# Implied semaphore waits left out, and the order of two remaining waits changed, in a four-layer float32 kernel

**Profile.** One profiled execution on the slowest core, in us unless ns is written; L12 is line 12 of the kernel. 1 busy time (PEld: TensorE's weight loads), 2 busy tenths in 40 slices (PEclk: granted clock), 3 DMA queues, 4 the chain that ended last, 5 costly groups with the idle time before them and its releaser, 6 DMA issues.

```text
span 83.0 us, 1743 instructions
## 1 busy us (share of the span) xinstructions
PE 72.5 (87%) x563; PEld 54.1 (65%) x563; DVE 58.0 (70%) x210; ACT 48.7 (59%) x133; POOL 30.5 (37%) x62
## 2 busy tenths in 40 slices
PE   4997999999999996939898999999998679788960
PEld 1344889856889775727564755998997368546840
DVE  1346797897668739776768342799999877898540
ACT  4300488368842708394967398997797653717530
POOL 7802190004952374000000030388778821164500
PEclk9999999999999999999999999999999999999999
DMA  1989600000000000000000000000000000000003
GB/s 24 242 279 402 266 13 0 0 8 0 4 0 0 0 0 0 8 4 0 0 0 0 8 0 0 0 0 0 0 8 8 0 0 0 0 0 0 0 0 126
DMA packets 1304, 2.91 MB, mean 35 GB/s; under 512 B 144, under 2 KB 784, under 8 KB 1296
## 3 DMA queue, kind: packets, MB, share of 16 engines
q1 hardware_dynamic: 1152, 2.68, 9.5%
q10 hardware_dynamic: 144, 0.13, 0.5%
HBM read 2.55 MB, written 0.26 MB: 34 GB/s over the span
## 4 chain that ended last, share of the span: by engine, by line
PE 57%; DVE 19%; POOL 8%; ACT 7%; issue 6%; POOLq 0%; ACTq 0%; DVEq 0%
PE bank L1149 6%; POOL vacc L269 5%; DVE nmx L760 4%; PE bank L926 4%; PE bank L1188 4%; DVE kacc L805 3%; POOL rs L221 3%; PE bank L1341 2%; PE bank L1176 2%; PE bank L1086 2%; DVE st L530 2%; ACT vprod L415 2%; PE bank L1000 2%; PE bank L1028 2%; DVE pairmax L755 2%
## 5 line engine op out<-in xcount | busy, mean ns | idle before, releaser
L221 POOL TENSOR_TENSOR rs<-ve,mhalf 128x2 f32<-128x2 f32 x8 | 5.6, 697 | 23.8 <-DVE ve L537 23.7
L269 POOL TENSOR_TENSOR vacc<-vacc,vprod 128x240 f32<-128x240 f32 (+1 forms) x16 | 10.7, 667 | 5.6 <-ACT vprod L415 3.8
L379 ACT ACTIVATE pT<-bank 128x512 f32<-128x512 f32 x16 | 8.5, 600 | 1.7 <-PE bank L1176 1.3
L1256 PE MATMUL bank<-convw,fsh 128*128 128x128 f32 x72 | 9.3, 276 | 0.0
L760 DVE TENSOR_REDUCE nmx<-bank 128x2 f32<-128x512 f32 x10 | 6.4, 688 | 3.5 <-PE bank L1149 3.5
L1256 PEld LDWEIGHTS bank<-convw,fsh 128*128 128x128 f32 x72 | 8.7, 191 | 0.1
L415 ACT ACTIVATE vprod<-bank,wc 128x256 f32<-128x256 f32 x16 | 6.6, 491 | 0.0
L240 POOL TENSOR_TENSOR convw<-wgc,tapw 128x128 f32<-128x128 f32 x9 | 3.8, 459 | 7.3 <-DVE wgc L707 7.3
L926 PE MATMUL bank<-warm 128*128 128x512 bf16 x13 | 5.4, 573 | 1.2 <-DVE warm L539 1.2
L805 DVE SCALAR_TENSOR_TENSOR kacc<-bank,wc,kacc 128x240 f32<-128x240 f32 (+1 forms) x16 | 6.3, 446 | 0.0
L1149 PE MATMUL bank<-km,qm 32*128 32x256 f32 x64 | 4.6, 400 | 0.0
(11 more groups left out here) (215 smaller groups left out, 187.3 us busy)
## 6 DMA issues: line engine op xcount, KB each, us to landing
wc<-in_pack_c SPq DMA_DIRECT2D x1, 649.0 KB, 7.8
wb<-in_pack_b SPq DMA_DIRECT2D x1, 612.0 KB, 6.7
tapw<-in_taps SPq DMA_DIRECT2D x1, 576.0 KB, 8.7
wa<-in_pack_a SPq DMA_DIRECT2D x1, 320.0 KB, 4.4
out<-y SPq DMA_DIRECT2D x2, 128.0 KB, 1.7
x<-in_x ACTq DMA_DIRECT2D x1, 128.0 KB, 2.9
x<-in_x SPq DMA_DIRECT2D x1, 128.0 KB, 2.7
wa<-in_pack_a SPq DMA_DIRECT2D x1, 72.5 KB, 2.6
```

The costliest lines, as they stand in the source:

```text
L221: nc.gpsimd.tensor_tensor(dst, src, mhalf[:, 0:width], ALU.pow).then_inc(done, 1)
L269: nc.gpsimd.tensor_add(vacc[b][:, oy, ox], vacc[b][:, oy, ox], vprod[n - 1][b][:, iy, ix]).then_inc(s[f"vsum_d{b}"], 1)
L379: nc.scalar.activation(pT2[u % PT2_RING][:, :, :], tiles(bank[SCORE_T_BANKS[u % HG]]), ACT.Exp).then_inc(s["e2_d"], 1)
L1256: product = nc.tensor.matmul(LA[b][:, j * C:(j + 1) * C], fsh[dx][b][:, row:row + H // NT, :].rearrange("p h w -> p (h w)"), convw[:, 3 * ...
```

**Timings so far.**

- time, 3 runs: 84.77, 84.9, 84.9 us (median 84.9)
- profiled execution: 85.11 us, span 83.0 us
- granted TensorE clock: full in all 40 slices
- TensorE products busy: 72.5 us (87% of the span), 563 instructions
- TensorE weight loads busy: 54.1 us (65%)
- VectorE busy: 58.0 us (70%), 210 instructions
- ScalarE busy: 48.7 us (59%), 133 instructions
- GpSimd busy: 30.5 us (37%)
- chain that ended last: PE 57%, DVE 19%, POOL 8%, ACT 7%, issue 6%

**Reference program.**

```python
def _L0_conv_ref(x, gamma, beta, wq, bq, wk, bk, wv, bv, wp, bp):   # group norm, 1-head attention over positions
    hn = _group_norm(x, gamma, beta).reshape(b, c, hw)
...
    attn = jax.nn.softmax(jnp.einsum('bci,bcj->bij', q, k) * scale, axis=-1)
    hattn = jnp.einsum('bcj,bij->bci', v, attn)
    out = jnp.einsum('oc,bcn->bon', wp, hattn) + bp[None, :, None]
    return out.reshape(b, c, h, w) + x

def _L1_conv_ref(x, Wq, bq, Wk, bk, Wv, bv, gamma_pam, gamma_cam):  # attention over positions, then over channels
    energy = jnp.einsum('bdi,bdj->bij', q, k)
    att = jax.nn.softmax(energy, axis=-1)
...
    pam = gamma_pam[0] * pout.reshape(b, c, h, w) + x
    cen = jnp.einsum('bci,bdi->bcd', pf, pf)
    catt = jax.nn.softmax(jnp.max(cen, axis=-1, keepdims=True) - cen, axis=-1)
    cout = jnp.einsum('bcd,bdn->bcn', catt, pf)
    return gamma_cam[0] * cout.reshape(b, c, h, w) + pam

def _L2_conv_ref(hidden_states, Wq, Wk, Wv, Wout, bout):            # 8 heads of 16, fixed embedding joined to q and k inputs
    scores = jnp.einsum('bhqd,bhkd->bhqk', q, k) * scale
    attn = jax.nn.softmax(scores, axis=-1)
    o = jnp.einsum('bhqk,bhkd->bhqd', attn, v)
...
    return o + hidden_states

def _L3_conv_ref(x, ...):                                           # linear attention block
    f = chan_ln(x, norm_g)
    q = dwconv3x3(conv1x1(f, q_w), q_dw)                            # k and v the same
    q = jax.nn.softmax(q, axis=-1) * scale
    k = jax.nn.softmax(k, axis=-2)
    ctx = jnp.einsum('bnd,bne->bde', k, v)
    out = jax.nn.silu(jnp.einsum('bnd,bde->bne', q, ctx))
    x = chan_ln(conv1x1(out, out_w), out_norm_g) + x
    hdn = jax.nn.gelu(conv1x1(chan_ln(x, ff_g1), ff_w1), approximate=False)
    return conv1x1(chan_ln(hdn, ff_g2), ff_w2) + x
```

**Change tried.** In each engine's program a wait is left out where another wait already guarantees it: an earlier wait of the same engine, or one whose signal can only have come after the event in question. 80 lines with a wait go and 27 are written anew, most of these a kept wait under a condition (the first batch item or the first tile alone). [...] No operation, no buffer and no order of stages changes. The diff, cut to the stages of the chain; in the others waits are dropped in the same way:

```diff
...
             def head_maxes(g, first, last):
...
                     grp = NG * b + g
-                    dve.wait_ge(s["cleared"], CLEARED_NMX)
-                    if b:
-                        dve.wait_ge(s["nT2_p"], grp - NG + 1)
                     for i in range(first, last):
                         u = grp * HG + i
-                        dve.wait_ge(s["s2_p"], u + 1)
                         col = QUAD * i + SHIFT_ROW[g]
                         if i in PAIRED.get(grp, ()):
                             dve.wait_ge(s["ex2_d"], 2 * (grp - 1) + i - HG + 3)
...
                         else:
+                            dve.wait_ge(s["s2_p"], u + 1)
...
             def head_excess(g, i):
...
                     act.wait_ge(s["s2_p"], grp * HG + i + 1)
-                    act.wait_ge(s["max2_d"], HG * grp)
...
             def group_scores(grp):
...
                 if grp == 0:
                     pe.wait_ge(s["x2_d"], NB)
                     pe.wait_ge(s["outwg_w"], 1)
-                else:
-                    pe.wait_ge(s["max2_d"], HG * grp)
                 if grp >= 3:
                     pe.wait_ge(s["oe2_d"], grp - 2)
-                pe.wait_ge(s["q2_d"], NG * b + g + 1)
-                pe.wait_ge(s["k2_d"], NG * b + g + 1)
                 if grp in PAIRED:
                     pe.wait_ge(s["kd2_d"], grp)
...
             def head_exp(u):
                 act.wait_ge(s["st2_p"], u + 1)
-                if u >= PT2_RING:
-                    act.wait_ge(s["pv2_p"], (u - PT2_RING) // HG + 1)
                 nc.scalar.activation(pT2[u % PT2_RING][:, :, :], tiles(bank[SCORE_T_BANKS[u % HG]]), ACT.Exp).then_inc(s["e2_d"], 1)
...
             def x1_sum(b):
-                for t in range(NT):
-                    dve.wait_ge(s[f"pv0_p{t}"], b + 1)
+                dve.wait_ge(s[f"pv0_p{NT - 1}"], b + 1)
                 dve.wait_ge(s["rb0_d"], b + 1)
                 nc.vector.tensor_mul(t0[b][:, :], bank[4 * b + 2][:, 0:N], rb0[b][:, :]).then_inc(s["vec"], 1)
                 vec_done("n0")
                 dve.wait_ge(s["vec"], vec_at("n0", b + 1))
-                dve.wait_ge(s["vec"], vec_at("xb0", b + 1))
                 nc.vector.tensor_add(x1[b][:, :], t0[b][:, :], xb0[b][:, :]).then_inc(s["x1_d"], 1)
...
             def k_taps(first, last):
                 def stage(b):
-                    dve.wait_ge(s["k1x1_p"], b + 1)
+                    if first == 0:
+                        dve.wait_ge(s["k1x1_p"], b + 1)
                     k1x1 = LD[b][:, 0:N].rearrange("p (h w) -> p h w", h=H)
                     for n in range(first, last):
                         dy, dx = CENTRE_FIRST[n]
                         (oy, ox), (iy, ix) = shifted(dy, dx)
-                        if n == 1:
-                            dve.wait_ge(s["cleared"], CLEARED_NMX + b + 1)
                         if n >= 2:
                             dve.wait_ge(s["vec"], vec_at(f"ktap{b}", n - 1))
...
             def k_max(b):
-                for n in (TAPS - 1, TAPS):
-                    dve.wait_ge(s["vec"], vec_at(f"ktap{b}", n))
+                dve.wait_ge(s["vec"], vec_at(f"ktap{b}", TAPS))
                 nc.vector.tensor_tensor_reduce(kc[b][:, :], kacc[b][:, 0, :, :].rearrange("p h w -> p (h w)"),
                                                kacc[b][:, 1, :, :].rearrange("p h w -> p (h w)"), -1.0, 3.0e38,
...
             def v0_product(b):
-                pe.wait_ge(s["wpv_w"], 1)
-                pe.wait_ge(s["hn0_d"], b + 1)
                 for t in range(NT):
                     last = nc.tensor.matmul(bank[4 * b + 2][:, t * C:(t + 1) * C], hn0[b][:, t * 128:(t + 1) * 128], wpvT[:, :],
...
             def scores0(t):
                 def stage(b):
-                    pe.wait_ge(s["q0_d"], b + 1)
-                    pe.wait_ge(s["k0_d"], b + 1)
-                    pe.wait_ge(s["wpv_w"], 2)
+                    if t == 0:
+                        pe.wait_ge(s["k0_d"], b + 1)
+                        pe.wait_ge(s["q0_d"], b + 1)
                     nc.tensor.matmul(bank[4 * b + SCORE0[t]][:, 0:N], q0[b][:, t * 128:(t + 1) * 128], k0[b][:, :],
                                      start=True, stop=True).then_inc(s[f"s0_p{t}"], 1)
...
             def qk1_product(b):
-                pe.wait_ge(s["prep_w"], PREP_WQK)
                 pe.wait_ge(s["x1_d"], b + 1)
+                if b == 0:
+                    pe.wait_ge(s["prep_w"], PREP_WQK)
                 nc.tensor.matmul(bank[4 * b][:, 0:N], wqk[:, :, :, :].rearrange("p n t r -> p (n t r)"), x1[b][:, :], start=True, stop=True).then_inc(s["qk1_p"], 1)
...
             def xb1_transposes(b):
-                pe.wait_ge(s["q1_d"], b + 1)
-                pe.wait_ge(s["k1_d"], b + 1)
-                pe.wait_ge(s["xb1_d"], b + 1)
+                if b == 0:
+                    pe.wait_ge(s["xb1_d"], NB)
                 for t in range(NT):
                     last = nc.tensor.transpose(bank[4 * b][:, t * C:(t + 1) * C], xb1[b][:, t * 128:(t + 1) * 128], ident)
...
             def p1_transposes(t):
                 def stage(b):
-                    pe.wait_ge(s["xb1T_d"], b + 1)
-                    for i in range(t + 1):
-                        pe.wait_ge(s[f"e1_d{i}"], b + 1)
+                    pe.wait_ge(s[f"e1_d{t}"], b + 1)
                     prob_transposes(bank[4 * b + PROB_T1[t]], p1[b], t, s[f"t1_p{t}"])
                 return stage
...
             def mix1(t):
                 def stage(b):
-                    pe.wait_ge(s["v1_d"], b + 1)
                     pe.wait_ge(s[f"pT1_d{t}"], b + 1)
+                    if t == 0:
+                        pe.wait_ge(s["v1_d"], b + 1)
                     for i in range(NT):
                         last = nc.tensor.matmul(bank[4 * b + PAM[t]][:, 0:C], pT1[b][:, i, t * 128:(t + 1) * 128], v1[b][:, i, :],
...
             def energy(b):
-                for t in range(NT):
-                    pe.wait_ge(s[f"pamT_d{t}"], b + 1)
+                pe.wait_ge(s[f"pamT_d{NT - 1}"], b + 1)
                 for t in range(NT):
                     last = nc.tensor.matmul(bank[4 * b + 1][:, 0:C], pamT[b][:, t, :], pamT[b][:, t, :],
...
             def group_mix(grp):
                 b, g = divmod(grp, NG)
-                pe.wait_ge(s["e2_d"], HG * (grp + 1))
-                pe.wait_ge(s["v2_d"], NG * (b + 1))
-                pe.wait_ge(s["max2_d"], min(HG * (grp + 2) + 1, NB * NG * HG))
+                if b:
+                    pe.wait_ge(s["e2_d"], HG * (grp + 1))
+                else:
+                    pe.wait_ge(s["max2_d"], HG * (grp + 2) + 1)
                 for kt in range(NT):
                     for i in range(HG):
...
             def k_1x1(b):
+                if b == 0:
+                    pe.wait_ge(s["on2_d"], NG + 1)
                 pe.wait_ge(s["f_d"], b + 1)
-                pe.wait_ge(s["on2_d"], NG + 1 + b)
                 nc.tensor.matmul(LD[b][:, 0:N], wgc[:, 0:C], fsh[1][b][:, 1:H + 1, :].rearrange("p h w -> p (h w)"),
                                  start=True, stop=True).then_inc(s["k1x1_p"], 1)
...
             def ff_product(b):
                 pe.wait_ge(s["hT_d"], b + 1)
-                pe.wait_ge(s["ffc_w"], 3)
                 for t in range(NT):
                     for j in range(2):
...
```

More of the change, by code:

```diff
@@ L315, in k1_evac @@
                 act.wait_ge(s["qk1_p"], b + 1)
-                act.wait_ge(s["bqk_w"], NT)
                 nc.scalar.activation(k1[b][0:NT * QUAD, :], bank[4 * b][NT * QUAD:2 * NT * QUAD, 0:N], ACT.Identity,
@@ L360, in v2_evac @@
                 act.wait_ge(s["v2_p"], b + 1)
-                act.wait_ge(s["cleared"], CLEARED_V2)
                 heads = tiles(bank[b], 4)[:, 0:NT, :].rearrange("p t (i e d) -> p t i e d", i=HG, e=NG)
@@ L369, in k2_evac @@
                 act.wait_ge(s["k2_p"], b + 1)
-                act.wait_ge(s["mask_d"], 2 + NG)
+                if b == 0:
+                    act.wait_ge(s["mask_d"], 2 + NG)
                 for g in range(NG):
@@ L401, in f_evac @@
                 act.wait_ge(s["ft_p"], b + 1)
-                act.wait_ge(s["cleared"], CLEARED_F)
                 nc.scalar.activation(fsh[1][b][:, 1:H + 1, :], f_rows(b), ACT.Copy).then_inc(s["f_d"], 1)
@@ L411, in stage @@
                 def stage(b):
-                    act.wait_ge(s["v1x1_p"], b + 1)
+                    if first == 0:
+                        act.wait_ge(s["v1x1_p"], b + 1)
                     for n in range(first, last):
@@ L454, in gelu_table @@
             def gelu_table(b):
-                act.wait_ge(s["cleared"], CLEARED_HALF)
                 nc.scalar.activation(gelu_first[:, :], mhalf[:, 0:1], ACT.Gelu).then_inc(s["table_set"], 1)
@@ L528, in norm_stats @@
                 for t in range(NT):
-                    dve.wait_ge(ready, count(t))
+                    if t == 0 or count(t) > count(t - 1):
+                        dve.wait_ge(ready, count(t))
```

(61 more changed lines are left out.)

**Estimate beforehand.** The prediction priced removed wait slots only where the chain of waits runs through them: 0.35 + 0.25 + 0.1 + 0.5 = 1.2 us of 84.9, so 83.7 us, range 82.7 to 84.6 us.

**Effect.** Change in run time: -1.3%.

The changed kernel takes 83.81 us (median of 4 runs, 83.64 to 83.93) against 84.9 us before: a ratio of 0.9873, 95% interval 0.9853 to 0.9893, so 1.1 us or 1.3% faster. The span of the profiled execution went from 83.0 to 81.8 us. Some executions of the kernels further down fell into a slower state and are left out of every ratio, so that three are left with the order alone changed, two with VectorE's and ScalarE's changes and five with the met wait ahead.

A forecast was written before the change was run, and what follows sets the result against it.

The forecast's parts named there:

- most waits that go cost nothing: All engines: a wait ahead of the one that binds costs nothing, and most removed waits are of that kind.
- The price of a wait: Chain slots: one removed wait is worth about 0.09 us, read ahead of a head-loop exponential and the key minimum.
- The rule: A removed wait pays only behind the wait that ends last, or where its engine is on the chain without a break.
- Head loop: VectorE before the first paired maximum, two heads with a second wait: a slot or more saved in three groups, 0.35 us.
- Exponentials: Ring wait of the exponentials, where the chain crosses ScalarE in the head loop: 0.25 us.
- Key minimum: Slots of 0.02 and 0.08 us ahead of the key minimum: 0.1 us gained.
- TensorE, forecast 0.5 us: Weight loads before block-two transposes, energies, that block's scores and head scores: five or six slots saved, 0.5 us.
- the idle rows: TensorE weight loads idle for "issue": 0.7 us before transposes, 0.6 energies, 0.5 block-two scores, 0.5 head scores; 2.3 in all.

The follow-up runs named there:

- the two twins: Changed kernel plus 360 met waits on the first memory fill's flag: ahead, each operation carrying its own wait, 84.56 us; on the operation, its own wait alone ahead, 88.41 us.

**Why the prediction was right in its total, and where its parts were not.**

**The total.** Forecast: 1.2 us less, 83.7 us. Measured: 1.1 us less, 83.81 us. The direction, the size and "most waits that go cost nothing" held. That the total came so near is in part luck, as the terms below show.

**The main cause.** It is the place of the wait that ends last, here called the binding one; a met wait is one whose signal came before. In the trace of the kernel before, each of the 147 operations that have waits on several semaphores carries the one written first, and the others stand in instructions ahead of it. At the first maximum of the fourth group the one carried was `cleared`, met at 3.90 us; the one that really ends last, `s2_p`, stood in an instruction recorded at 42.09 us, and the maximum started at 42.18, 0.73 us after VectorE's operation before it. With only the order of the waits changed, the wait instruction there is recorded at 40.10 us, over a microsecond ahead of the maximum (41.14), which carries `s2_p` and starts after 0.63 us of idle time. In time, that change of the order, with all 166 wait instructions of the three engines kept, took the kernel to 0.9889 of the time before (0.9864 to 0.9914); with the whole change 0.9873 (0.9853 to 0.9893). Adding 360 instructions with met waits ahead of the operations of the changed kernel made it 84.56 us, 0.8 us slower; the same 360 with the waits exchanged, so that the binding one stands alone, made it 88.41 us.

The records of instructions show the order in time, at the hand-over inside VectorE of the two twins above. With the met wait ahead, its instruction is recorded at 69.14 us, before the operation ahead of it has even started (69.22), and the operation that carries its own wait starts at 69.41 us, 0.03 us after that one's end. With the binding wait alone, the instruction that holds it is recorded at 72.40 us, behind the end that it waits for, and the operation starts at 72.46 us, 0.09 us after that end.

**The price of a wait.** The forecast said 0.09 us for a removed wait that stands behind the one that ends last. The size held: the lead, by which an operation starts sooner than in the kernel before, grows in steps of 0.06 to 0.10 us. The rule did not describe where this change gains. The forecast looked for a superfluous instruction behind the binding wait. What stood behind it was the operation itself, and the superfluous wait was carried by that, as at the first maximum of the fourth group. The forecast rested on the author's reading that the last wait written is the one carried; the semaphores in the trace of the kernel before contradict it in all 147 operations that wait for several. Yet a met wait can cost what the forecast said: with one added to every wait of the changed kernel, a second instruction, of met waits alone, stood ahead of VectorE's sums of x4, and they started 0.12 us after the GpSimd result that they need, against 0.02 us.

**Head loop, forecast 0.35 us from the waits of the paired maxima.** The number came out (the lead grows from 0.60 to 0.92 us over the four groups) and the place did not. The "issue" of 0.41 us that the chain had there lay under a reduction that was still running: 1.21 us from that reduction to the first paired maximum before, 1.20 after. The gain is at the first maximum of each group, where VectorE's idle time fell from 0.73 to 0.63 us in the third and fourth. It stayed 0.73 with TensorE's changes alone and was 0.63 with VectorE's and ScalarE's.

**Exponentials, forecast 0.25 us.** Nothing. The copy ahead of them took 0.38 us and the slots passed beneath it: 0.28 us from its start to the first exponential, before and after. ScalarE lost 21 of 26 wait instructions, but none of its operations that still has a wait carries another, and in the trace with VectorE's and ScalarE's changes alone no step of the lead appears on ScalarE first.

**Key minimum, forecast 0.1 us.** VectorE's lead rose from 1.10 to 1.57 us there and was back at 1.11 us by the centred feed-forward weights: the chain goes through GpSimd's sums, 1.04 us ahead when they end. The gain went into idle time of VectorE that the forecast had not looked at.

**TensorE, forecast 0.5 us.** Timed alone, 0.58 us (ratio 0.9932). But the idle rows from which it was taken gave only 0.2 of their 2.3 us. The 0.58 us come in steps of about 0.06 us at products that had their binding wait alone, from the first of the second layer to those of the last.

**What the forecast left out.** The start of the kernel: in the two traces the lead grows by 0.26 us there, a fifth of the whole. There the changed kernel also swaps the two waits ahead of the product of the group means; with that swap alone the kernel took 1.0002 of the time before (0.9986 to 1.0019). The step was mostly a single execution's: the same three warm-up products took 1.23 us in one trace, 0.81 in the other and 1.44 with the swap.

So two terms, the head loop and TensorE, came near their size though the places from which they were read gave little or nothing, and two were nothing. What made up for these came at hand-overs that the forecast had not listed. The total was not derived; that it fits is luck.

**What to carry to other kernels.**

Find out from the trace which of several waits the operation carries (here the one written first, in all 147 operations of the kernel before that wait for several semaphores), and see that it is the one that ends last: that alone gave all of this gain that the timing can tell (0.9889 against 0.9873). Then a met wait matters little (360 of them cost 0.8 us), and leaving it out is worth doing where it pushes a binding one off the operation (0.10 us at the first maximum of the fourth group), or where it makes a second wait instruction ahead of an operation on the chain (0.10 us at the sums of x4). Before pricing an "issue" on a chain, look at the engine's own timeline: here an operation was still running under it in two places, and nothing was gained there (1.21 against 1.20 us from the reduction to the first paired maximum, 0.28 us in both from the copy to the exponentials).

**What the runs showed of the hardware that was not expected.**

A wait that binds and stands in its own instruction cost 0.06 to 0.10 us more at a hand-over than one carried by the operation, on TensorE and VectorE alike: with the order of the waits alone changed, VectorE's idle time before the first maximum of the fourth group fell from 0.73 to 0.63 us, and TensorE's first weight load of the second layer started 0.054 us after the end of VectorE's sum in x1 where it had been 0.115 us. A met wait in its own instruction added nothing at a hand-over inside VectorE (0.02 us of issue between the mean and the operation behind it, as in the changed kernel), and 0.10 us at the sums of x4, where it made a second wait instruction.

VectorE's first key minimum took 0.88 to 0.89 us in all four kernels in which its binding wait stands alone (the kernel before; with TensorE's changes alone; with the two waits at the start swapped; and with a met wait on every operation) and 0.42 to 0.43 us in all four in which it carries that wait, over the same data. The second item's took 0.42 to 0.50 us in all eight. In the first four kernels the wait instruction is recorded 0.04 us after the end of the last sum (57.70 us behind 57.66 in the kernel before), with the order alone changed at 56.24 us, 0.36 us ahead of the minimum that carries the wait. So the longer time went with the binding wait standing alone in all eight. That this is its cause is not shown, since no run moved this one wait by itself, and why the second item's is not longer was not tried.
